# Index tables in four steps, priming by three engines, and the MLP of a four-layer attention stack written out

### What does this kernel compute?

```python
x = L0(x, ctx)      # memory attention, sigmoid gate, RMS norm
# L1: two experts, chosen per token
mixed = where(vm, x @ v_qkv, x @ l_qkv); q, k, v = split(mixed)
h = h + where(vm, attn @ v_dense, attn @ l_dense)          # causal self attention, rotary
h = h + softmax(cq @ ck.T) @ cv @ cdense_w                  # cross attention
mi = rms_norm(h, ln_post_attn_w)                            # I = 688
v_out = silu(mi @ v_gate) * (mi @ v_up) @ v_down
l_out = silu(mi @ l_gate) * (mi @ l_up) @ l_down
h = h + where(vm, v_out, l_out)
x = L2(h, ctx, mask); x = L3(x, ctx, mask)   # q, k, v, softmax over masked context, Wo, then a GELU MLP
```

### What was edited?

- `index_rows` becomes four steps, `("index", 0)` to `("index", 3)`, put into the order between phase 0 and phase 1 ahead of the rotary steps `qk.B.0`, `qk.B.1`, `dense.A.0` and `ck.A`; before, it ran as one block behind that order.
- The "empty" semaphores are set by GpSimd, VectorE and ScalarE, a third each, and every engine waits for all three.
- The MLP is written out on all engines. The table positions are constants then, and TensorE reads the offset for `down` within the `gu` product ahead of it, and the one for `gu` within the `down` product ahead of it.
- At the end of the MLP the pieces `kv` of the next layer are rounded and split within the last iteration (`LATER`), and the order between MLP and third layer is another: norms and transposes of the next layer first, `q` pieces earlier.

```diff
     3: """
-        hT.0.0 hT.0.1 gu.1.0 gu.1.1 gu.1.2 round.kv.0 down.0 split.kv.0 round.kv.1 split.kv.1 ctx2.0 finish.kv.0 hT.1.0 round.kv.2 finish.kv.1
-        split.kv.2 hT.1.1 round.kv.3 finish.kv.2 split.kv.3 norm_ln.0 finish.kv.3 k2.0.0 mrow.0 k2.0.1 round.q.0
-        round.q.1 split.q.0 down.1 split.q.1 finish.q.0 scale_ln.0 finish.q.1 k2.0.2 norm_ln.1 k2.0.3 round.q.2
-        round.q.3 split.q.2 nT2.0 ctx2.1 split.q.3 finish.q.2 finish.q.3 scale_ln.1 nT2_low.0 k2.1.0 k2.1.1 q2.0.0
-        q2.0.1 round.o.0 q2.0.2 q2.0.3 scores.media.0.0.0 v2.0.0.0 round.o.1
+        norm_ln.0 hT.0.0 hT.0.1 gu.1.0 gu.1.1 scale_ln.0 gu.1.2 norm_ln.1 nT2.0 down.0 ctx2.0 scale_ln.1 hT.1.0 hT.1.1
+        k2.0.0 round.q.0 k2.0.1 round.q.1 split.q.0 nT2_low.0 k2.0.2 finish.q.0 split.q.1 nT2.1 finish.q.1
+        down.1 k2.0.3 ctx2.1 round.q.2 mrow.0 round.q.3 split.q.2 nT2_low.1 finish.q.2 split.q.3 k2.1.0 finish.q.3
+        k2.1.1
+        q2.0.0 q2.0.1 round.o.0 q2.0.2 q2.0.3 scores.media.0.0.0 v2.0.0.0 round.o.1
         scores.media.0.0.1 gather.8 k2.1.2 split.o.0 k2.1.3 scores.media.0.0.2 v2.0.0.1 round.o.2 scores.media.0.0.3
-        share.media.0.0.0 gather.9 nT2.1 split.o.1 mrow.1 gather.10 finish.o.0 nT2_low.1 v2.0.1.0 scores.media.0.1.0
+        share.media.0.0.0 gather.9 split.o.1 mrow.1 gather.10 finish.o.0 v2.0.1.0 scores.media.0.1.0
         round.o.3 split.o.2 scores.media.0.1.1 finish.o.1 share.media.0.0.2 gather.11 gather.12 q2.1.0 q2.1.1
         scores.media.0.1.2 scores.media.0.1.3 split.o.3 turn.media.0.0.0 finish.o.2 v2.0.1.1 q2.1.2 q2.1.3
         share.media.0.1.0 gather.13 gather.14 gather.15 turn.media.0.0.1 finish.o.3""",
...
+    if ph.index == 1:
+
+        for i, s in enumerate([("qk", B_, 0), ("qk", B_, 1), ("dense", A_, 0), ("ck", A_)]):
+            steps.insert(steps.index((ph, 0, s)), (ph, 0, ("index", i)))
+    return steps
+LATER = {3: "round.kv.0 round.kv.1", 5: "split.kv.0 round.kv.2", 7: "split.kv.1 finish.kv.0", 9: "round.kv.3 split.kv.2",
+         11: "finish.kv.1 split.kv.3", 13: "finish.kv.2 finish.kv.3"}
+
+
+def of_names(text):
+    return [tuple(int(x) if x.isdigit() else x for x in step.split(".")) for step in text.split()]
+
+
+def written_out(ph):
+
+
+    steps = []
+    for it in range(ph.iters - 1):
+        steps += [(ph, it + early, s) for s, early in ph.body]
+        if it == ph.iters - 2:
+            next_one = PHASES[ph.index + 1]
+            for at in sorted(LATER, reverse=True):
+                n = len(steps) - len(ph.body) + at
+                steps[n:n] = [(next_one, 0, s) for s in of_names(LATER[at])]
-        def run(eng, stages, ready=None, entered=None, unrolled=()):
+        def run(eng, stages, ready=None, entered=None):
+
+            def do(p, it, s):
+                if s[0] in stages:
+                    stages[s[0]](p, it, s, ps[p.bank[s]] if s in p.bank else None)
 
             for ph in PHASES:
                 if ready:
                     ready(ph)
                 for p, it, s in between(ph):
-                    if s[0] in stages:
-                        stages[s[0]](p, it, s, ps[p.bank[s]] if s in p.bank else None)
+                    do(p, it, s)
                 if entered:
                     entered(ph)
-
-                def once(it):
-                    for s, early in ph.body:
-                        if s[0] in stages:
-                            stages[s[0]](ph, it + early, s, ps[ph.bank[s]] if s in ph.bank else None)
-
-                if ph.index in unrolled:
-                    for it in range(ph.iters - 1):
-                        once(it)
+                if ph.index == 2:
+                    for p, it, s in written_out(ph):
+                        do(p, it, s)
                 else:
                     with eng.Fori(0, ph.iters - 1) as it:
-                        once(it)
+                        for s, early in ph.body:
+                            do(ph, it + early, s)
             for p, it, s in between(None):
-                if s[0] in stages:
-                    stages[s[0]](p, it, s, ps[p.bank[s]] if s in p.bank else None)
+                do(p, it, s)
 
         VECTOR_FIRST = 3
         POS_HOT, VIDEO_MASKS = VECTOR_FIRST + 5, VECTOR_FIRST + 9
         VECTOR_SETUP = 27
         LANES = 8
+        INDEXED_BY = (LANES, LANES + 5, LANES + 9, LANES + 10)
...
+        def prime(eng, share):
+
+            for (kind, event), n in [item for item in PRIME.items() if item[1]][share::3]:
+                eng.sem_inc(sems[kind, event], n)
+            eng.sem_inc(primed, 1)
...
-            sp.wait_ge(primed, 1)
+            sp.wait_ge(primed, 3)
...
-            gu_of = {}
+            starts = {}
+
+            def load_start(table, k):
+
+                if 0 <= k < HALVES * BLOCKS:
+                    starts[table.name, k] = pe.value_load(table[0:1, k:k + 1], min_val=0, max_val=DC * GU)
 
             def start_of(table, it, u):
 
-                return pe.value_load(table[0:1, bass.ds(it * UNITS + u, 1)], min_val=0, max_val=DC * GU)
+                k = it * UNITS + u
+                if (table.name, k) not in starts:
+                    load_start(table, k)
+                return starts.pop((table.name, k))
...
-                    gu_of[u] = start_of(at_gu, it, u)
+                    starts["gu", u] = start_of(at_gu, it, u)
+                if j == 1:
+                    load_start(at_down, it * UNITS + u - 1)
                 at, n = THIRDS[j]
                 for c in range(DC):
                     x, x_lo = (rounded(x_part1(u, low)[:, c * P:(c + 1) * P]) for low in range(2))
-                    part = bass.ds(gu_of[u] + c * GU, GU)
+                    part = bass.ds(starts["gu", u] + c * GU, GU)
...
                 start = start_of(at_down, it, u)
                 for f in range(F1C):
+                    if f == 2:
+                        load_start(at_gu, it * UNITS + u + 2)
...
-            def index_rows():
-
-                steps = [LANES]
+            def index_rows(ph, it, s, bank):
+
+                done = [INDEXED_BY[s[1]]]
 
                 def then(t):
                     t.then_inc(indexed, 1)
-                    steps[0] += 1
-                    dve.wait_ge(indexed, steps[0])
+                    done[0] += 1
+                    dve.wait_ge(indexed, done[0])
 
                 before, total = counts[:, 0, :], counts[:, 1, :]
-                dve.wait_ge(indexed, LANES)
+                dve.wait_ge(indexed, done[0])
                 to, at = place[:, 0, :], place[:, 1, :]
-                then(dve.tensor_tensor(to, total, before, ALU.subtract))
-                then(dve.tensor_tensor(to, to, token_at[:, :], ALU.add))
-                then(dve.tensor_tensor(at, before, to, ALU.subtract))
-                then(dve.tensor_tensor(at, at, vm[:, :, 0], ALU.mult))
-                then(dve.tensor_tensor(at, at, to, ALU.add))
-                then(dve.tensor_tensor(reached, at.unsqueeze(2).broadcast_to([P, B, BLOCKS + 1]),
-                                       block_at[:, :].unsqueeze(1).broadcast_to([P, B, BLOCKS + 1]), ALU.is_ge))
-                then(dve.tensor_copy(dest_in_half[:, :], at))
-                then(dve.tensor_reduce(to, reached[:, :, 1:BLOCKS], AX_X, ALU.add))
-                then(dve.tensor_tensor(in_block, reached[:, :, 0:BLOCKS], reached[:, :, 1:BLOCKS + 1], ALU.subtract))
-                then(dve.scalar_tensor_tensor(out=to, in0=to, scalar=float(-P), in1=at, op0=ALU.mult, op1=ALU.add))
-                then(dve.tensor_tensor(lane_hot, to.unsqueeze(2).broadcast_to([P, B, P]),
-                                       lane.unsqueeze(1).broadcast_to([P, B, P]), ALU.is_equal))
-                then(dve.tensor_scalar(block_hot[:, :, 0, :], in_block, token[:, 0:1], float(HALF_ROWS), ALU.mult, ALU.mult))
-                then(dve.tensor_tensor(block_hot[:, :, 1, :], in_block,
-                                       row_id[:, :].unsqueeze(2).broadcast_to([P, B, BLOCKS]), ALU.mult))
-                second = running[:, 0, :, 0:BLOCKS]
-                then(dve.tensor_tensor(second, block_at[:, 0:BLOCKS].unsqueeze(1).broadcast_to([P, HALVES, BLOCKS]),
-                                       total.rearrange("p (h b) -> p h b", h=HALVES)[:, :, 0:1]
-                                       .broadcast_to([P, HALVES, BLOCKS]), ALU.is_ge))
-                for table, stride in ((at_gu, DC * GU), (at_down, F1C * D)):
-                    then(dve.tensor_scalar(table[:, :].rearrange("p (h k) -> p h k", h=HALVES), second, float(stride), None,
-                                           ALU.mult))
-                return steps[0]
-
+                if s[1] == 0:
+                    then(dve.tensor_tensor(to, total, before, ALU.subtract))
+                    then(dve.tensor_tensor(to, to, token_at[:, :], ALU.add))
+                    then(dve.tensor_tensor(at, before, to, ALU.subtract))
+                    then(dve.tensor_tensor(at, at, vm[:, :, 0], ALU.mult))
```

(56 more changed lines are left out.)

### What does the profiler show before the change?

How to read it: one execution, slowest core, us unless ns; L and a number is a source line. 1 busy time by engine, 2 the same in 40 slices (tenths; PEclk the granted TensorE clock), 3 DMA queues, 4 the chain that set the end, 5 groups by cost and what they waited for, 6 DMA issues and landing times.

```text
span 1385.4 us, 31389 instructions
## 1 busy us (share of the span) xinstructions
PE 1267.7 (92%) x10080; PEld 1030.7 (74%) x10081; DVE 825.2 (60%) x1761; ACT 761.8 (55%) x2905; POOL 487.5 (35%) x640
## 2 busy tenths in 40 slices
PE   7978699999998788997799999989989999998999
PEld 6844355555555467777688888889978889887999
DVE  4764666566667644445466665665656565566764
ACT  2333666577566743335666666653377656666422
POOL 2344565576656322341523223310013323223000
PEclk9999899999999799998899999999999999999999
DMA  5230000000000003122200000020001000000000
GB/s 182 76 132 12 5 13 1 13 12 12 12 0 13 23 28 129 41 50 72 32 5 5 4 4 4 0 100 0 0 1 66 6 4 8 4 0 2 9 23 30
DMA packets 19907, 39.23 MB, mean 28 GB/s; under 512 B 2736, under 2 KB 13872, under 8 KB 19184
## 3 DMA queue, kind: packets, MB, share of 16 engines
q1 hardware_dynamic: 16656, 33.75, 7.0%
q0 software_dynamic: 3168, 4.46, 1.7%
HBM read 31.65 MB, written 6.55 MB: 28 GB/s over the span
## 4 chain that ended last, share of the span: by engine, by line
PE 70%; issue 9%; DVE 8%; POOL 7%; ACT 5%; POOLq 0%; DMA 0%; DVEq 0%; ACTq 0%
PE bank L1029 61%; PE bank L1042 10%; ACT p L1892 2%; POOL p L2121 2%; DVE stats L1494 1%; POOL o L2121 1%; DVE pT L1464 1%; DVE nmax L1582 1%; POOL kv L2102 1%; POOL xn L2086 1%; POOL x_all L2155 1%; POOL kv L2121 1%; POOL kv L2112 1%; DVE w_ff_rounded L1651 1%; ACT kv L1892 0%
## 5 line engine op out<-in xcount | busy, mean ns | idle before, releaser
L1892 ACT ACTIVATE p<-bank,nmax 128x128 f32<-128x128 f32 x512 | 181.3, 396 | 82.7 <-DVE nmax L1582 82.6
L1582 DVE TENSOR_REDUCE nmax<-bank 128x4 f32<-128x512 f32 x256 | 165.1, 684 | 97.0 <-PE bank L1029 95.7
L1464 DVE COPY pT<-bank 128x512 f32<-128x512 f32 x256 | 164.3, 680 | 88.9 <-PE bank L1042 88.3
L2121 POOL TENSOR_TENSOR p<-p,rshare 128x512 f32<-128x512 f32 x128 | 132.3, 1054 | 203.2 <-DVE rshare L1589 203.1
L1029 PE MATMUL bank<-w_ff_rounded,hT_rounded 128*128 128x256 f32 x768 | 167.8, 286 | 4.2 <-ACT w_ff_rounded L2032 3.8
L1029 PE MATMUL bank<-kv,hT 64*128 64x128 f32 (+2 forms) x1280 | 140.6, 348 | 1.0 <-ACT p L1892 0.9
L1029 PE MATMUL bank<-pT,kv 128*32 128x128 f32 (+1 forms) x2048 | 113.7, 284 | 26.5 <-DVE pT L1464 16.3
L1029 PEld LDWEIGHTS bank<-pT,kv 128*32 128x32 f32 (+1 forms) x2048 | 80.3, 124 | 72.6 <-issue 25.3
L1029 PEld LDWEIGHTS bank<-w_ff_rounded,hT_rounded 128*128 128x128 f32 x768 | 129.9, 194 | 5.4 <-issue 4.2
L1029 PE MATMUL bank<-w_ff_rounded,o_rounded 128*128 128x256 f32 (+1 forms) x472 | 116.3, 292 | 10.6 <-issue 10.6
L1892 ACT ACTIVATION_READ_ACCUMULATOR p<-bank,nmax 128x1 f32 x512 | 120.1, 235 | 0.0
(11 more groups left out here) (217 smaller groups left out, 3268.3 us busy)
## 6 DMA issues: line engine op xcount, KB each, us to landing
ctxT<-in_ctxT SPq DMA_DIRECT2D x32, 128.0 KB, 2.4
w_att<-in_w2a SPq DMA_DIRECT2D x1, 3072.0 KB
w_att<-in_w3a SPq DMA_DIRECT2D x1, 3072.0 KB
w_ff<-in_w1b SPq DMA_DIRECT2D x4, 688.0 KB, 6.1
w_att<-in_w1a SPq DMA_DIRECT2D x1, 2304.0 KB
y_sorted<-o SPq DMA_DIRECT2D x18, 128.0 KB, 1.7
hT<-in_xT SPq DMA_DIRECT2D x8, 256.0 KB, 3.1
o<-in_x SPq DMA_DIRECT2D x8, 256.0 KB, 2.7
```

What stands on the lines that cost most here:

```text
L1464: dve.tensor_copy(dst, src).then_inc(sems[s[0], "copied"], 1)
L1582: dve.tensor_reduce(nmax[:, s[4], :], bank[:, :].rearrange("p (h t) -> p h t", h=QUAD), AX_X, ALU.max, negate=True).then_inc(sems[s[0], "m ...
L1892: t = act.activation(p[:, part], bank[:, part], ACT.Exp, bias=nmax[:, g, j:j + 1], accum_out=rsum[:, g, j:j + 1])
L2121: t = pool.tensor_tensor(p, p, rshare[:, g + n, :].unsqueeze(2).broadcast_to([P, QUAD, P]), ALU.mult)
```

### How long did it take before?

| | |
|---|---|
| median of three runs | 1387.81 us |
| profiled execution: own time, span | 1387.2 us, 1385.4 us |
| TensorE matmul busy | 1267.7 us (92%) |
| TensorE weight load busy | 1030.7 us (74%) |
| VectorE, ScalarE, GpSimd busy | 825.2 us (60%), 761.8 us (55%), 487.5 us (35%) |
| mean granted clock of TensorE | 0.975 |
| share of TensorE in the chain that ended last | 70%, with 9% issue |
| busy 500 to 516 us (16 us of the MLP) | TensorE 14.03, VectorE 6.60, ScalarE 5.92, GpSimd 4.30 us |

### Faster or slower?

Run time went down by 1.3%.

The changed kernel takes 1369.06 us (median of four runs, 1363.6 to 1371.91) against 1386.64 us before: a ratio of 0.9867, 95% interval 0.9832 to 0.9903, so 18.4 us less (1.33%), of the 25.5 us forecast. Four more runs of it in a later series gave 1367.29 us and 0.9861 (0.9843 to 0.9878). The profiled execution took 1371.91 us, with a span of 1370.1 us.

What follows compares the result with a forecast made beforehand. The prediction took TensorE, 92% busy, to bound the kernel almost everywhere the change acts. Its terms of 13, 6, 2 and 4.5 us summed to 25.5 us off 1387.8, giving 1362 us, range 1352 to 1374.

Steps and rivals of the forecast that it cites:

- 13 us from the MLP loop: MLP loop: idle before products with table-read offsets, 1.7 us an iteration, 13.7 us over eight; 13 us gained.
- 6 us from the index tables: Index block on VectorE, 9.1 us long, TensorE idle 9.49 us behind it; in four steps 6 us gained.
- 2 us from the priming: Kernel start: TensorE waits until 6.30 us; a third per engine ends near 2.5 us, then loads must land; 2 us gained.
- 4.5 us from the new order at the end of the MLP: Before the key products: idle stretches of 4.83 and 3.56 us about halved, with some half-clock matmuls; 4.5 us gained.
- I expect nearly all of it back: MLP loop: reading one product ahead with constant table positions returns 13 us of 13.7 us idle.
- named this price as its rival: Written-out loops stall on instruction fetch, reads cost TensorE 0.5 us each, 18 us in all; ends at 1393; slower 0.03.
- fit only partly: Index tables: four steps of 1.5 to 3 us against gaps of 1.6 to 2.3 us, some delay stays; 6 us gained.
- weight pieces rounded earlier and norms ahead of the last products should remove about half: End of the MLP: about half of the 4.83 and 3.56 us idle goes, with some half-clock matmuls; 4.5 us.
- the terms add up: Whole kernel: terms lie one behind another in time, nothing downstream absorbs them; sum 25.5 us.

Runs made afterwards that it cites:

- Both repairs together: Changed kernel with the gate/up offset read in the gate/up product ahead and kv pieces spread over the last three MLP iterations: 0.9805, median 1357.84 us.

### Why the forecast of 25.5 us was too large, part by part

The prediction had four terms: 13 us from the MLP loop, 6 us from the index tables, 2 us from the priming and 4.5 us from the new order at the end of the MLP. Alone, the parts measured 7.9, 8.0, 0 and 0 us, together 15.9 us; all of them but the new end, together, measured 17.9 us, and the changed kernel 18.4 us (0.9867), within the intervals of 2 us and more. The main cause of the measured gain is thus two parts of about 8 us each: TensorE no longer stands idle for the index block, and an MLP block takes 7.6 instead of 8.2 us. The direction was right, 1369 us lies within the range of 1352 to 1374, and the 7 us above 1362 come from three terms that were too large (by 5.1, 2 and 4.5 us) and one that was too small (by 2 us); two of the four bring nothing that was measured, and the range was wide enough to hold that.

**The MLP, forecast 13 us, measured 7.9 us.** The mechanism was right: the gaps of 0.6 to 0.7 and 0.4 us were the reads of the offsets and the work on their positions. The step that failed is "I expect nearly all of it back", from the read one product ahead and constant positions. It gave back 0.6 us of 0.85 us a block. The runs take it apart: written out, with constant positions, but read in place, a block went from 8.22 to 7.79 us; reading ahead brought it to 7.54 to 7.6; and reading the gate/up offset in the gate/up product instead of in the down product brought it to 7.14 us and the kernel from 1367.3 to 1362.1 us (by the ratios 3.1 us less). The rest had thus only moved, into the middle of the down product, where two matmuls start 0.43 instead of 0.12 us apart and which is 0.40 us longer in all. The two reads fared differently. The one for `down`, moved into the gate/up product, gave back the 0.65 us between the transposes and the down product (0.88 us with the read in place, 0.22 us without). The one for gate/up had nothing left to give: in the written-out kernel with the reads in place its product started 0.57 us behind the transposes, the same as with the read elsewhere, and its new place cost the 0.40 us. The size of the term was sound, then, and the place was not: 14 blocks took 115.1 us before, 107.3 us in the changed kernel and 101.5 us with both reads in the gate/up product. The read of 0.30 us and its register work of 0.15 us (fused register operations) are hidden in the gate/up product, whose matmuls follow every 0.21 us, and not in the down product with one every 0.12 us. A step of the prediction that named this price as its rival, 0.5 us a read with stalled fetching, was too dark: a read costs 0.40 us, and only one of the two in a block does, and no gap of the written-out blocks is one that would need fetching to explain it (with both reads in the gate/up product a block takes 7.14 us, with no idle time marked).

Of the reason why the one product hides it and the other does not, only this much is shown. The Trainium skill ("TensorE: Matmul & The Clock Gate", "Architectural detail: the array is 16× 32×32, not 1× 128×128", on engine queue depths) gives TensorE a queue of 64 instructions. No run here shows its depth; six matmuls of the down product ahead of the read were not enough to hide it, which would fit a queue that is nearly empty there because the products run as fast as they are issued, but this was not measured.

**The index tables, forecast 6 us, measured 8.0 us.** The prediction took the block's 9.1 us as VectorE's own work, to be placed again in four pieces. 2.5 us of it were not: the four pieces take 1.0, 1.8, 2.3 and 1.5 us, 6.6 us in all. Three of the small instructions had stood behind GpSimd (the last section has the rows). The step that failed is that the pieces "fit only partly" into the gaps and some delay stays. With the index steps alone changed, the idle stretch of 9.49 us is gone and TensorE's work from 115 to 139 us, beside all four pieces, took 24.08 instead of 24.01 us: the pieces cost it 0.07 us there. The cutting matters more than the earlier place: with the four pieces one behind the other in the place of the last one, the kernel was about 6 us slower than the changed one, and TensorE stood idle for 5.9 us at 137 us.

**The priming, forecast 2 us, measured 0.** The prediction sized the term by when the counting ends and guessed at the load behind it. The first matmul started at 5.4 instead of 6.3 us, held by the first context load, so only 0.9 us could be had. Of these, little arrived: in six of ten executions with the priming divided TensorE waits 0.6 to 2.1 us at 22 us for a later context load, which it did not wait for with one priming engine. Over fourteen profiled executions the first statistics of the first layer ran at 26.1 to 27.6 us with one priming engine (four executions) and at 25.8 to 28.1 us with three (ten), so any gain is within the spread by then. In some executions a stretch at 1.2 GHz took more at 78 us (sixteen matmuls 4.67 instead of 3.62 us with the priming divided alone). This happened in seven of ten executions with three priming engines and in one of four with one, and not in every execution of the same kernel; whether dividing the priming has a part in it is open. What is measured is that the time of the kernel did not move (1.0000, 0.9989 to 1.0011).

**The end of the MLP, forecast 4.5 us, measured 0.** The measured 0 is by the medians; the intervals leave some 4 us. Here the step failed that "weight pieces rounded earlier and norms ahead of the last products should remove about half". The pieces did take 2 us off the wait ahead of the first key product (4.83 to 2.79 us). But all twelve steps stood within one iteration, ScalarE was busy with its eight for 4.2 us on end ahead of a copy of the running gate/up product, VectorE scales the next block behind that copy, and TensorE waited 3.20 us and then ran at half the clock for a while. With the old end put back the kernel took 1367.1 us, with the new one 1367.3. With the pieces spread over two iterations the stall went, and the time was 0.9849 of before; with the same spread and the old order it was 0.9846. So the order by itself brings nothing that can be measured: it has 3.55 us of waits in three places instead of 3.56 us in one. The traces tell what the pieces are worth: from the last `hT` transposes but two of the MLP to the first key rows of the third layer it was 40.1 us before, 41.4 us in the changed kernel, 36.7 us with the pieces spread and 37.3 us with the pieces spread and the old order. Rounding early had 3 us in it; crowding lost them.

**That the terms add up** held within the intervals: 15.9 us one by one and 18.4 us together. Both repairs together (the spread over three iterations this time, not two) took the changed kernel from 0.9861 to 0.9805, the 3.1 and 1.7 us that they brought singly and 3 us more, of which the intervals can take up all. This best kernel needs 1357.8 us.

### What carries over to other kernels?

A wait that is moved ahead into other work is gone only if that work hides it: look for it in its new place by the distance between starts, since the profile marks what costs 0.40 us inside a run of overlapping matmuls as idle time of 0.15 to 0.22 us. Move one read at a time: of the two here, one gained 0.65 us a block by it and the other lost 0.40 us. Work taken from a bottleneck's wait and packed into a neighbouring stretch must be spread to the size of the gaps there (steps of 0.6 us one by one, not 4.2 us at once), and a copy that the next product needs goes ahead of it. Before sizing a term by an instruction's duration, see whether an instruction of the same shape is shorter elsewhere.

### What did the runs show of the hardware that was not expected?

Small VectorE instructions took five times as long beside GpSimd. Timeline of the kernel before, VectorE and GpSimd, inside the index block:

```profile
147.82 2.07 POOL L2121 TENSOR_TENSOR kv<-kv,rshare 128x512 f32<-128x512 f32 x2 [1.18 <-DVE rshare L1589]
...
148.03 0.90 DVE L1736 TENSOR_TENSOR place<-counts,place 128x16 f32<-128x16 f32 x1
...
148.97 0.96 DVE L1737 TENSOR_TENSOR place<-place,vm 128x16 f32<-128x16 f32 x1
...
149.99 1.91 POOL L2086 TENSOR_TENSOR xn<-x_all,rstd_in 128x1024 f32 x1
150.17 1.90 DVE L1739 TENSOR_TENSOR w_ff<-place,block_at 128x160 f32<-128x160 f32 x1
```

The two 128x16 instructions take 0.90 and 0.96 us here and 0.17 us each in the changed kernel, the comparison 1.90 and 0.32 us. They end when GpSimd's do: 149.93 beside 149.89 us, and 152.07 beside 151.90 us. In the changed kernel GpSimd is idle at the first step, and it is at work for 1.27 us from 122.27 us on, where the subtraction of 0.31 us takes 0.93. The Trainium skill ("SBUF — State Buffer", "SBUF: two separate sides") says that VectorE instructions with two SBUF inputs and GpSimd instructions that read SBUF share one port pair, which whoever starts first holds for its whole instruction. The trace agrees: each of the slow instructions has two inputs in SBUF, and ends at most 0.2 us behind GpSimd's. It agrees the other way round too. Changed kernel:

```profile
125.54 2.28 DVE L1796 TENSOR_TENSOR w_ff<-place,w_ff 128x2048 bf16<-128x2048 f32 x1
125.70 3.25 POOL L2148 TENSOR_TENSOR o<-xn 128x512 f32<-128x512 f32 x1 [2.16 <-DVE xn L1626]
```

The same GpSimd product took 1.27 us at 122.27 us. Here it starts 0.16 us behind VectorE's instruction of 2.28 us, takes 3.25 us and ends 1.13 us after it.

The other surprise is that the granted clock differs between two executions of one kernel in the same stretch (0.86 and 1.00 from 74 to 86 us), after the same idle time (1.87 and 1.86 us ahead of the product at 77 to 78 us). Runs of one kernel lay 3 to 12 us apart, and single profiles could not have placed terms of 2 us.
